# Gated cross-attention block on one core: all values matmuls of a unit in one run behind the row sums, at the head of the next unit

### What is the reference?

```python
x = layer_norm(x, ln_m_g, ln_m_b)
lat = layer_norm(latents, ln_l_g, ln_l_b)
q = lat @ Wq
kv = jnp.concatenate([x, lat], axis=1) @ Wkv
k, v = jnp.split(kv, 2, axis=-1)
q, k, v = (split_heads(q), split_heads(k), split_heads(v))
dots = jnp.einsum('bhid,bhjd->bhij', q, k) * scale
attn = jax.nn.softmax(dots, axis=-1)
out = jnp.einsum('bhij,bhjd->bhid', attn, v)
out = out.transpose(0, 2, 1, 3).reshape(b, m, heads * dim_head)
return out @ Wout
```

### Which lines change?

The hardware loop is written out, and the order of TensorE's work is new: the five values blocks of unit u-1 stand in one run, behind the row sums of unit u-2, near the head of unit u, and the rest of unit u holds only scores, row maxima and v's projection. The scores for the row maxima are made in two overlapping pieces of 296 columns, not of 512 and 78. The reciprocal of the row sums is no longer taken on VectorE over 512 columns (but for the last three units): ScalarE copies the sums to SBUF, a transfer lays them out as columns, VectorE takes the reciprocal of 8 columns, and transfers through DRAM spread them over 64 partitions again. The normalising multiply goes from VectorE to GpSimd, and the weights of the projections have two buffers. The turned maxima go to PSUM bank 7 instead of a score bank.

```diff
+    KH = (KV // 2 + 2) // 2 * 2
+    STEP_V = 6
+    DIRECT = B * HP - 3
...
+            def columns_of_sums(v):
+                sp.wait_ge(sem("s_saved"), v + 1)
+                for h in range(2):
+                    sp.dma_start(scol[DH * h:DH * (h + 1), :], srow[DH * h:DH * h + 1, :]).then_inc(sem("scol_loaded"), 16)
+
+            def spread_shares(v):
+                sp.wait_ge(sem("rcol_ready"), v + 1)
+                sp.dma_start(shares.rearrange("h (p c) -> (h p) c", p=DH), rcol[:, :]).then_inc(sem("shares_stored"), 16)
+                sp.wait_ge(sem("shares_stored"), 16 * (v + 1))
+                if v:
+                    sp.wait_ge(sem("normed"), v)
+                for h in range(2):
+                    sp.dma_start(rsum[DH * h:DH * (h + 1), :], shares[h].partition_broadcast(DH))\
+                        .then_inc(sem("rsum_loaded"), 16)
...
+            def normalise(v):
+                pool.wait_ge(sem("rsum_loaded"), 32 * (v + 1))
+                pool.wait_ge(sem("o_saved"), v + 1)
+                if v:
+                    pool.wait_ge(sem("proj_full"), v)
+                pool.tensor_tensor(onorm[:, :], osb[v % 2][:, :], rsum[:, :], ALU.mult).then_inc(sem("normed"), 1)
+
...
+            def save_sums(v):
+                act.wait_ge(sem("sums_full"), v + 1)
+                if v:
+                    act.wait_ge(sem("scol_loaded"), 32 * v)
+                act.activation(srow[:, :], sums_bank(v), ACT.Copy).then_inc(sem("s_saved"), 1)
...
+            def row_max(c, r):
+                j = 2 + r + (2 + r >= STEP_V)
+                dve.wait_ge(sem("x_full"), XSTEPS * c + j + 1)
+                dve.tensor_reduce(nmax[:, c % 2, r // TILES, r % TILES:r % TILES + 1],
+                                  xb(c, j).rearrange("p (a n) -> p a n", a=2)[:, :, 0:KH], AX.XY, ALU.max,
                                   negate=True).then_inc(sem("max_done"), 1)
 
...
+            def share_columns(v):
+                dve.wait_ge(sem("scol_loaded"), 32 * (v + 1))
+                if v:
+                    dve.wait_ge(sem("shares_stored"), 16 * v)
+                dve.reciprocal(rcol[:, :], scol[:, :]).then_inc(sem("rcol_ready"), 1)
+
...
-            def scores_for_max(i, c, r):
-                b, j, h, t = c % 2, 3 + r, r // TILES, r % TILES
+            def scores_for_max(c, r):
+                b, h, t = c % 2, r // TILES, r % TILES
+                j = 2 + r + (2 + r >= STEP_V)
                 if r == 0:
-                    pe.wait_ge(sem("q_lo"), i * 4 + 2 * c + 2)
+                    pe.wait_ge(sem("k_lo"), 2 * c + 2)
                 elif r == 1:
-                    pe.wait_ge(sem("v_ready"), i * 4 + 2 * c + 2)
+                    pe.wait_ge(sem("q_lo"), 2 * c + 2)
+                elif j == STEP_V + 2:
+                    pe.wait_ge(sem("v_ready"), 2 * c + 2)
                 else:
-                    pe.wait_ge(sem("max_done"), i * (4 * TILES) + 2 * TILES * c + r - 1)
+                    pe.wait_ge(sem("max_done"), 2 * TILES * c + r - 1 + (j == STEP_V + 1))
                 if t == 0:
-                    pe.wait_ge(sem("q_dup"), i * 4 + 2 * c + h + 1)
-                pe.matmul(xb(c, j)[:, 0:N], qq[b][:, h, P * t:P * (t + 1)], kk[b][:, h, 0:N], start=True, stop=True)
-                pe.matmul(xb(c, j)[:, N:KVP], qq[b][:, h, P * t:P * (t + 1)], kk[b][:, h, N:KVP],
-                          start=True, stop=True).then_inc(sem("x_full"), 1)
-
+                    pe.wait_ge(sem("q_dup"), 2 * c + h + 1)
+                for a in range(2):
+                    first_key = a * (KV - KH)
+                    ins = pe.matmul(xb(c, j)[:, N * a:N * a + KH], qq[b][:, h, P * t:P * (t + 1)],
+                                    kk[b][:, h, first_key:first_key + KH], start=True, stop=True)
+                ins.then_inc(sem("x_full"), 1)
...
+            def sums(v):
+                pe.wait_ge(sem("pool_added"), (JT - 1) * (v + 1))
+                if v == U - 2:
                     pe.wait_ge(sem("max_done"), U * 2 * TILES)
-                elif not (isinstance(i, int) and 2 * i + c == 0):
-                    pe.wait_ge(sem("x_added"), i * 2 + c + 1)
+                elif v >= 2:
+                    pe.wait_ge(sem("x_added"), v - 1)
+                if v < U - 2:
+                    pe.wait_ge(sem("shifts"), 2 * (v + 3))
                 for h in range(2):
-                    ins = pe.matmul(mb(i, c)[DH * h:DH * (h + 1), :], ones_f[:, 0:DH], psm[c % 2][:, h, :],
+                    ins = pe.matmul(sums_bank(v)[DH * h:DH * (h + 1), :], ones_f[:, 0:DH], psm[v % 2][:, h, :],
                                     start=True, stop=True)
-                ins.then_inc(sem("mb_full"), 1)
...
+            def unit(u):
+                c = u + 1
+                scores(u, 0, 0)
+                proj_k(c)
+                turn_max(u, 1)
+                proj_q(c)
+                scores(u, 0, 1)
+                if u >= 2:
+                    sums(u - 2)
+                if u:
+                    for jt in range(JT):
+                        values(u - 1, jt)
+                scores_for_max(c, 0)
+                scores(u, 1, 0)
+                scores_for_max(c, 1)
+                scores(u, 1, 1)
+                scores_for_max(c, 2)
+                scores(u, 2, 0)
+                scores_for_max(c, 3)
+                scores(u, 2, 1)
+                proj_v(c)
+                scores_for_max(c, 4)
+                scores(u, 3, 0)
+                scores_for_max(c, 5)
+                scores(u, 3, 1)
+                turn_max(c, 0)
+                scores_for_max(c, 6)
+                scores(u, 4, 0)
+                scores_for_max(c, 7)
+                scores(u, 4, 1)
+                if u >= 3:
+                    out_proj(u - 3)
 
```

More of the change, by code:

```diff
@@ L161, in sb @@
             return scope.enter_context(nc.sbuf_tensor(name, shape, dt))
-        wx = sb("wx", [P, 3 * P])
+        wx = [sb(f"wx{k}", [P, 3 * P]) for k in range(2)]
         wqk_hi = sb("wqk_hi", [P, 2 * P], F32R)
@@ L167, in flamingo_block @@
         kv_lo = [sb(f"kv_lo{b}", [P, N], F32R) for b in range(B)]
-        wo = sb("wo", [P, D])
+        wo = [sb(f"wo{k}", [P, D]) for k in range(2)]
         qq = [sb(f"qq{b}", [P, 2, N], F32R) for b in range(B)]
@@ L283, in xb, with sums_bank, proj_bank @@
             return xbuf[(u + j) % 2]
-        def mb(i, c):
-            last = isinstance(i, int) and 2 * i + c >= U - 2
-            return bank(2 * (2 * i + c - (U - 2))) if last else mbank
-        block = stack.enter_context(nc.Block())
[L293 to L297, removed]
+        def sums_bank(v):
+            return bank({U - 2: 0, U - 1: 2}.get(v, 7))
+        def proj_bank(v):
+            return bank({U - 4: 1, U - 2: 0, U - 1: 2}.get(v, 7))
+        turned = mbank[0:TILES, 0:P]
+        block = stack.enter_context(nc.Block())
         def over_groups(body):
@@ L314, in _, with load_wx, load_wo @@
             load_x(1)
[L315 to L328, removed]
+            def load_wx(i):
+                if i >= 2:
+                    sp.wait_ge(sem("x_full"), XSTEPS * (2 * i - 3) + STEP_V + 1)
+                sp.dma_start(wx[i % 2][:, :], wqkv_in[i]).then_inc(sem(f"wx_loaded{i % 2}"), 16)
+            def load_wo(i):
+                if i >= 2:
+                    sp.wait_ge(sem("proj_full"), 2 * i - 2)
+                sp.dma_start(wo[i % 2][:, :], wout_in[i]).then_inc(sem(f"wo_loaded{i % 2}"), 16)
+            load_wx(0)
+            load_wo(0)
+            def columns_of_sums(v):
[11 more added lines that the diff above has]
+                        .then_inc(sem("rsum_loaded"), 16)
             later = ((rw, rw_in), (wsgu, wsgu_in), (wsdn, wsdn_in), (wgu, wgu_in[0]), (wdn, wdn_in[0]), (wqv, wqv_in),
@@ L342, in _ @@
             sp.dma_start(spread[:, :], strip_rows).then_inc(sem("spread_loaded"), 16)
-            over_pairs(sp, pair)
+            load_wx(1)
+            load_wo(1)
+            for u in range(U):
+                if u % 2 == 1 and 3 <= u < U - 1:
+                    load_wx((u + 1) // 2)
+                if 2 <= u < DIRECT + 2:
+                    columns_of_sums(u - 2)
+                    spread_shares(u - 2)
+                if u % 2 == 1 and u >= 7:
+                    load_wo((u - 3) // 2)
+            load_wo(HP - 1)
             def load_blend(q, k):
@@ L442, in split_weights @@
                     .then_inc(sem("wqk_hi_ready"), 1)
-                pool.wait_ge(sem("wqk_hi_ready"), i + 1)
-                pool.tensor_tensor(wqk_lo[:, :], wx[:, 0:2 * P], wqk_hi[:, :].bitcast(F32), ALU.subtract)\
+                pool.wait_ge(sem("wqk_hi_ready"), i)
+                pool.tensor_tensor(wqk_lo[:, :], wx[i % 2][:, 0:2 * P], wqk_hi[:, :].bitcast(F32), ALU.subtract)\
                     .then_inc(sem("wqk_lo_ready"), 1)
[L447 to L453, removed]
-                    .then_inc(sem("pool_added"), 1)
[L455 to L462, removed]
@@ L473, in _ @@
+            for u in range(U - 1):
```

(269 more changed lines are left out.)

280 lines of the change are left out of this document (83 added, 197 removed).

### Where does the old version spend its time?

One profiled execution on the slowest core, in us unless ns is written; L12 is line 12 of the kernel. 1 busy time (PEld: TensorE's weight loads), 2 busy tenths in 40 slices (PEclk: granted clock), 3 DMA queues, 4 the chain that ended last, 5 costly groups with the idle time before them and its releaser, 6 DMA issues.

```text
span 497.8 us, 7621 instructions
## 1 busy us (share of the span) xinstructions
PE 469.4 (94%) x2571; PEld 286.1 (57%) x2571; DVE 355.5 (71%) x582; ACT 279.0 (56%) x488; POOL 202.6 (41%) x149
## 2 busy tenths in 40 slices
PE   7889999999999999999999999984799999899897
PEld 5655555555555555565555544751466666577636
DVE  6876687887887887878788777775577755667641
ACT  4577567558558558657657642241456767626322
POOL 7254664574574484494394380003533332000000
PEclk9999999999999999999999999996599999999999
DMA  8830000000000000000000000013368877300001
GB/s 233 259 125 2 1 17 0 5 16 0 5 16 0 5 16 0 6 15 0 18 3 0 7 0 7 9 49 81 110 170 217 208 216 191 75 0 2 1 1 43
DMA packets 16251, 26.50 MB, mean 53 GB/s; under 512 B 3043, under 2 KB 11365, under 8 KB 16101
## 3 DMA queue, kind: packets, MB, share of 16 engines
q1 hardware_dynamic: 14693, 23.06, 16.3%
q0 software_dynamic: 1536, 3.15, 2.6%
HBM read 22.78 MB, written 3.42 MB: 53 GB/s over the span
## 4 chain that ended last, share of the span: by engine, by line
PE 76%; DVE 10%; ACT 6%; DMA 3%; issue 2%; POOL 2%; POOLq 0%; DVEq 0%
PE psum L1310 16%; PE psum L1298 10%; PE psum L1299 7%; PE psum L1276 6%; PE psum L1262 3%; PE psum L1528 3%; PE psum L1322 3%; PE psum L1330 3%; DMA xr<-rows,tok 2%; PE psum L1232 2%; PE psum L1519 2%; PE psum L1551 2%; PE psum L1685 1%; PE psum L1719 1%; PE psum L1706 1%
## 5 line engine op out<-in xcount | busy, mean ns | idle before, releaser
L539 ACT ACTIVATE pt<-psum 128x512 f32<-128x512 f32 (+1 forms) x160 | 92.6, 593 | 100.4 <-PE psum L1299 100.0
L840 DVE TENSOR_REDUCE nmax<-psum 128x1 f32<-128x589 f32 x128 | 95.8, 761 | 31.2 <-PE psum L1277 30.0
L461 POOL TENSOR_TENSOR psm<-psm,pt 128x1024 f32<-128x1024 f32 (+1 forms) x45 | 109.5, 2434 | 3.9 <-POOL psm L453 0.5
L1310 PE MATMUL psum<-pt,vv 128*64 128x512 f32 (+1 forms) x320 | 86.3, 618 | 0.0
L453 POOL TENSOR_TENSOR psm<-pt 128x1024 f32<-128x1024 f32 x15 | 35.7, 2382 | 116.7 <-ACT pt L539 116.7
L1298 PE MATMUL psum<-qq,kk 128*128 128x512 f32 (+1 forms) x160 | 73.4, 459 | 0.5 <-DVE qlm L846 0.5
L492 POOL DMA_INDIRECT xr<-rows,tok x32 | 31.3, 979 | 86.6 <-DVE tok L1003 79.3
L1299 PE MATMUL psum<-qlm,ko 68*128 68x512 f32 (+1 forms) x160 | 63.5, 397 | 0.0
L859 DVE RECIPROCAL rsum<-psum 128x256 f32<-128x256 f32 x32 | 55.7, 1747 | 6.3 <-PE psum L1338 3.6
L1276 PE MATMUL psum<-kk,qq 128*128 128x512 f32 x128 | 55.2, 433 | 0.0
L1298 PEld LDWEIGHTS psum<-qq,kk 128*128 128x128 f32 (+1 forms) x160 | 28.8, 180 | 45.6 <-issue 39.8
(11 more groups left out here) (249 smaller groups left out, 789.4 us busy)
## 6 DMA issues: line engine op xcount, KB each, us to landing
wgu<-in_wgu_dram SPq DMA_DIRECT2D x8, 768.0 KB, 7.1
tw<-in_tw_dram SPq DMA_DIRECT2D x16, 256.0 KB, 5.4
wdn<-in_wdn_dram SPq DMA_DIRECT2D x8, 384.0 KB, 4.0
strips<-zeros_b SPq DMA_DIRECT2D x1, 2048.0 KB, 8.0
spread<-strips SPq DMA_DIRECT2D x1, 2048.0 KB, 9.6
wx<-in_wqkv_dram SPq DMA_DIRECT2D x8, 192.0 KB, 2.4
xs<-in_x_dram SPq DMA_DIRECT2D x2, 256.0 KB, 3.6
wo<-in_wout_dram SPq DMA_DIRECT2D x8, 64.0 KB, 1.8
```

What stands on the lines that cost most here:

```text
L461: pool.tensor_tensor(psm[b][0:w, :, :], psm[b][0:w, :, :], pt[b][0:w, jt, :, :], ALU.add)\
L539: act.activation(pt[b][0:w, jt, h, :], sbank[h][0:w, :], ACT.Exp, scale=SCALE)\
L840: dve.tensor_reduce(nmax[:, b, r // TILES, r % TILES:r % TILES + 1], xb(c, j)[:, 0:KV], AX.X, ALU.max, negate=True).then_inc(sem("max_done ...
L1310: ins = pe.matmul(obank[DH * h:DH * (h + 1), :], vv[b][0:w, jt, DH * h:DH * (h + 1)], pt[b][0:w, jt, h, :], start=(jt == 0), stop=(jt == J ...
```

### How long did it take before?

| what | before |
|---|---|
| median of 3 runs | 497.72 us |
| the profiled execution, its span | 499.48 us, 497.8 us |
| TensorE busy | 469.4 us (94%) |
| VectorE, ScalarE, GpSimd busy | 355.5, 279.0, 202.6 us |
| chain that ended last, share of TensorE | 76% |
| one unit, from its first scores to those of the next | 276.55 to 294.78: 18.23 us |
| busy in 135 to 160 us: TensorE, VectorE, ScalarE, GpSimd | 24.94, 19.97, 17.66, 13.71 of 25 us |
| granted TensorE clock in that stretch | 1.00 |

### Did it help?

Slower: a run takes 8.4% more time than it did.

| | before | changed |
|---|---|---|
| median | 497.71 us | 541.62 us (540.74 to 542.17) |
| ratio | | 1.084, 95% interval 1.0806 to 1.0874 |
| span of the profiled execution | 497.8 us | 540.2 us |
| TensorE busy in the span | 469.4 us (94%) | 470.2 us (87%) |
| mean granted TensorE clock of the span | 0.976 | 0.924 |

The medians alone give a ratio of 1.088.

The account below looks back on a forecast made before the run. TensorE was taken to bound the attention units. 497.7 us less 33 of savings, plus 3 for the last unit and 10 of new waits, gave 478, taken as 477 us, range 467 to 489.

Parts of the forecast that it names:

- the way round by transfers has a unit of slack: Row-sum reciprocals' detour by transfers: claimed to have one unit of slack; no time was entered for it in the sum.
- Only what shortens TensorE's own stream counts: Sixteen attention units: TensorE sets the pace at 18.2 us a unit; VectorE and ScalarE have slack of a fifth to a third.
- The new waits, 10 us: Stretch without values: VectorE and ScalarE need 7 to 8 us, as long as TensorE; 0.7 us of waits a unit.
- The savings: Full units: values and row sums in one run save 1.9 us, 296-column pieces 0.5; 33 us over fourteen units.
- The last unit: Last attention unit: takes four more values blocks, adding about 3 us.
- The rival named in the prediction: Values run: two score banks starve ScalarE, dense stretch then waits every step, 2.6 us a unit, 503 us; slower 0.06.

### Why was the prediction wrong?

The main cause: the loads of the projections' weights were put behind waiting transfers on SyncE's queue, and came too late in every second unit. With nothing changed but the place of these loads in SyncE's program, the kernel took 488.2 us instead of 541.6. Of these 53.4 us, 36.4 are standstill of TensorE ahead of the k projection and the output projection, and the rest, some 16 to 17 us (good to some 2 us), is the lower clock behind the stalls: with the loads left late and 13 or 14 dummy matmuls run in each wait, the clock rose from 0.92 to 0.97 and the kernel took 532.3 us, though dummies and leftover waits then lasted 43.0 us.

- **The step that failed** is "the way round by transfers has a unit of slack": the prediction let the reciprocals of the row sums go through DRAM by SyncE's transfers and took this detour to cost nothing. For the reciprocals themselves that was near enough right: with the loads early, GpSimd waits for them 5.4 us in all. But SyncE issues its transfers in the order of its program, and takes its waits in that order as well. This is that program in the changed kernel (a cut; load_wx loads the weights of q, k and v, load_wo those of the output projection):

```python
for u in range(U):
    if u % 2 == 1 and 3 <= u < U - 1:
        load_wx((u + 1) // 2)
    if 2 <= u < DIRECT + 2:
        columns_of_sums(u - 2)
        spread_shares(u - 2)
    if u % 2 == 1 and u >= 7:
        load_wo((u - 3) // 2)
```

  Each load stands behind a store of the reciprocals and the transfers that spread them, and these wait for VectorE's reciprocal behind the fifth row maximum of a unit, and then for the store to land (1.4 us from its issue at 151.73 to the first spreading transfer at 153.14). So one load of the q, k and v weights, whose buffer had been free since 109.94, was issued at 154.28. TensorE wanted the split weights at 155.5; GpSimd had the load at 157.47 and had split it at 158.88. This wait was never in the sum.
- **"Only what shortens TensorE's own stream counts"** held only as long as nothing else lengthened it. The trace before, with TensorE busy 99% of a middle stretch, can't show a wait that the change brings. It had to be read from the change itself, where two loads move behind new waits on the same engine.
- **The new waits, 10 us**: this term was sized for VectorE and ScalarE in the stretch without values matmuls, at 0.7 us a unit. With the loads early TensorE is busy 16.87 us of a full unit of 17.10, and two pauses show in the lines below. The scores behind q's projection take 0.59 us (263.92 to 264.51) where such a matmul takes 0.24, and the pair of score pieces that waits for ScalarE to save v takes 0.65 (275.08 to 275.73) where one takes 0.27: together 0.7 us, as forecast, but only half of it in the stretch without values. The 53.4 us came from SyncE.
- **The savings** were there, somewhat smaller. With the loads early a full unit goes from 261.52 to 278.62, 17.10 us, against 18.23 before: 1.13 us less, where the forecast was 2.4 of savings (values matmuls in one run, and two pieces of 296 columns for 512 and 78) less 0.7 of new waits, 1.7. With 0.7 of waits the savings were some 1.9. TensorE's timeline of that kernel:

```profile
263.52 0.40 PE L1255 MATMUL psum<-kv_lo,wqk_hi 128*128 128x512 f32 x1
264.04 0.47 PE L1323 MATMUL psum<-qq,kk 128*128 128x512 f32 x1
264.35 0.40 PE L1324 MATMUL psum<-qlm,ko 68*128 68x512 f32 x1
264.68 1.08 PE L1349 MATMUL psum<-psm,ones_f 128*64 128x512 f32 x4
265.58 4.46 PE L1335 MATMUL psum<-pt,vv 128*64 128x512 f32 x20
269.98 0.54 PE L1299 MATMUL psum<-kk,qq 128*128 128x296 f32 x2
...
270.59 0.40 PE L1324 MATMUL psum<-qlm,ko 68*128 68x512 f32 x1
270.82 0.44 PE L1299 MATMUL psum<-kk,qq 128*128 128x296 f32 x2
...
274.69 0.39 PE L1324 MATMUL psum<-qlm,ko 68*128 68x512 f32 x1
275.19 0.54 PE L1299 MATMUL psum<-kk,qq 128*128 128x296 f32 x2
```

  A pair of 296 columns takes 0.27 us (270.99 to 271.26), as forecast. Row sums and values in a run end 5.77 us after the scores before them (264.75 to 270.52, the pair included), less 0.27 about 5.5 us; the forecast was 5.25. It priced each further block at 0.81 us, the difference of two lengths; by their ends (265.76 to 270.04) the five blocks take 0.86 each. On the other side, a values block that stood behind a short piece of 78 columns cost less before than the 1.20 us of the one that was read. In the trace before:

```profile
285.75 0.20 PE L1277 MATMUL psum<-kk,qq 128*128 128x78 f32 x1
285.79 0.47 PE L1298 MATMUL psum<-qq,kk 128*128 128x512 f32 x1
...
286.56 0.20 PE L1277 MATMUL psum<-kk,qq 128*128 128x78 f32 x1
286.68 1.08 PE L1310 MATMUL psum<-pt,vv 128*64 128x512 f32 x4
287.69 0.50 PE L1298 MATMUL psum<-qq,kk 128*128 128x512 f32 x1
```

  Such a block lies between ends at 286.76 and 288.19, and less the 0.31 that scores take behind a short piece without a block (285.95 to 286.26), it costs 1.12 us. The longer matmul behind the short piece was thus counted in both terms of the savings. Three of the six blocks of that unit stand behind short pieces, so this is some 0.2 us, and the run another 0.25: about the 0.5 us that the savings fell short.
- **The last unit** takes 30.5 us with the loads early (278.62 to 309.17), and 25.3 before (294.78 to 320.04): 5.3 us more, where 3 were forecast for four more values blocks. TensorE's marked waits there are 2.45 us against 0.85.
- Together, 14 x 1.13 - 5.3 is 10.5 us. The attention ends 10.9 us earlier in the trace with the loads early (309.17 against 320.04), and the medians differ by 11.0 us (499.18 to 488.22; the interval of the ratio allows 5 to 13). So even without the stalls the forecast gain of 21 us would have been twice too large, though the time would have lain at the upper end of the range.
- **The rival named in the prediction**, that ScalarE starves during the run of values because scores have only two banks, and then holds up every step behind it, did not happen: in the changed kernel TensorE's marked waits for exponentials are three of 0.8 us, 2.5 us in all. The time ended on the slower side for another reason.

The Trainium skill, "TensorE: Matmul & The Clock Gate", section "HAM oscillation — how this bites in real kernels", describes this pattern: a loop that waits for a transfer each time starts its matmuls at the half rate each time, and the loss is half of the time spent so. This trace agrees in kind: the clock was 0.50 to 0.71 in the 3.4 us behind each of the ten stalls, and behind the one that ended at 158.98 the k projection's matmuls followed one another at 0.42 us (159.55, 159.97) instead of 0.23 (138.27, 138.50). The Trainium skill, "DMA: Bandwidth & Descriptors", section "Rules for kernel authors", says to issue a transfer early and to wait for it late; the runs agree, with 53.4 us between the two orders of SyncE's program.

### What carries over to other kernels?

When a change puts transfers that wait for results onto a queue, look at what stands behind them in the program of the same issuing engine: each later load takes over their waits, and its own slack has to be counted from there. For TensorE, always busy before, a stall of 3 to 5 us cost its length here and then a lower clock on the work behind it, so ten short stalls cost 53 us for 36 us of standstill. Order the loads by when they can be issued, not by when they were written.

### What did the runs show of the hardware that was not expected?

TensorE's ten stalls cost nearly half as much again as their length, 53.4 us for 36.4: behind one of 5.15 us the granted clock was 0.50 in the 3.4 us that followed and 0.72 in the next 3.4 us, and even behind the shortest (3.17 us) it was 0.71 and 0.79. And values matmuls gain less from standing in a run than one isolated block of them (one key tile, four records) suggests: of the blocks read before, one behind scores cost 1.20 us and one behind a 78-column piece 1.12, while a further block in a run costs 0.86.
